# Starting both halves of the first layer's keys together, with two GpSimd clips placed ahead of a layer norm

## The edit

Layer 0's keys begin with a step KF for each of the first two depth tiles, which does both halves (c = 0, then 1); then follow half 0 and half 1 of the second slab, half 0 of the third, the turn of x, half 0 of the fourth; half 0 is then normed, x's rows are multiplied, and half 1 is finished over all four row tiles. The loads follow that order: x now comes behind six slabs instead of four. The clips of FFN slabs 5 and 6 stand ahead of the second LN in GpSimd's order, and the wait for the finished xn is gone. The last product's columns are cut 512, 384, 128 instead of 384, 384, 256. All places of splits are new (the lists are left out here), and slab 7's clip on VectorE moves from place 412 to 399.

```diff
-UP_COLS = (slice(0, 384), slice(384, 768), slice(768, HID))
+UP_COLS = (slice(0, 512), slice(512, 896), slice(896, HID))
...
+    for m in range(2):
+        multiply(("wk0", m, 0), "KF", m)
+    multiply(("wk0", 0, 1), "KV", "k", 0, 1)
+    multiply(("wk0", 1, 1), "KV", "k", 1, 1)
+    multiply(("wk0", 0, 2), "KV", "k", 0, 2)
+    turn_x(0)
+    multiply(("wk0", 0, 3), "KV", "k", 0, 3)
+    normed_keys(0, range(CT))
+    for i in range(PAIRS):
+        multiply(("wk0", 0, i), "KX", 0, i)
+    put("KN", 0, CT)
+    put("KS", 0, CT)
+    for i in range(2):
+        multiply(("wk0", 1, i), "KX", 1, i)
+    turned_keys(0, range(2))
+    multiply(("wk0", 1, 2), "KV", "k", 1, 2)
+    turned_keys(0, range(2, KVT))
+    multiply(("wk0", 1, 3), "KV", "k", 1, 3)
+    normed_keys(1, range(KVT))
...
+    put("WP", 5)
+    put("WP", 6)
     put("LN", 1)
     put("XN", 1)
-    for k in range(5, KS - 1):
-        put("WP", k)
...
 CLIPS_AT = (
-    412,
+    399,
 )
...
+            for m in range(2):
+                sp.dma_start(raw_of(ring[m])[:, 0:BANK], source(ring[m])[:, 0:BANK]).then_inc(first_loaded[m], 16)
+                load_context(m)
+            for m in range(2):
+                sp.dma_start(raw_of(ring[m])[:, BANK:SLAB], source(ring[m])[:, BANK:SLAB]).then_inc(loaded[m], 16)
+            load(2)
+            load_context(2)
+            load_context(3)
+            load(3)
+            load(4)
+            load_context(4)
+            load_context(5)
+            load(5)
+            load_context(6)
+            load_context(7)
             sp.dma_start(x_sb[:], io["x"]).then_inc(x_loaded, 16)
...
-                    if e[1] == 5:
-                        pool.wait_ge(x_spread, 2)
...
+                elif e[0] == "KF":
+
+                    m = e[1]
+                    for c in range(2):
+                        if m == 0:
+                            pe.wait_ge(first_low, c + 1)
+                        else:
+                            wait_split(pe, ("wk0", c, 0))
+                        if c == 0:
+                            pe.wait_ge(c_low, m + 1)
+                        for t in range(CT):
+                            done = product(KV_BANKS["k", c][t][0:CR, :], [tile(t, hl, m) for hl in range(2)], slab_tile(("wk0", c, 0), m, BANK), m == 0, False)
+                    done.then_inc(multiplied, 1)
```

## The program it belongs to

```python
x = x + tanh(g_xattn[0]) * L0_xattn(layernorm(x), ctx, Wq, Wk, Wv, Wo, q_norm_w, k_norm_w)  # 32 heads, 8 kv heads, dim 128
x = x + tanh(g_ffn[0])   * L0_ffn(layernorm(x), weight)                                      # clipped to +-448, [1024, 1024]
x = x + tanh(g_xattn[1]) * L1_xattn(layernorm(x), ctx, Wq, Wk, Wv, Wo)                       # 16 heads, 4 kv heads, dim 96
x = x + tanh(g_ffn[1])   * L1_ffn(layernorm(x), A, B, Wr, br)                                # 8 experts of rank 16

def L0_xattn(latents, context, ...):          # latents 112 x 1024, context 375 x 1024 per core
    kv = concatenate([context, latents], axis=1)
    k = rms_norm((kv @ Wk).reshape(...), k_norm_w)
    v = (kv @ Wv).reshape(...)
    q = rms_norm((latents @ Wq).reshape(...), q_norm_w)
    return softmax(q k^T / sqrt(128)) v @ Wo

def L0_ffn(x, weight):
    x_scale = 448 / max(max|x|, EPS);  w_scale = 448 / max(max|weight|, EPS)
    return clip(x * x_scale) @ clip(weight * w_scale) / (x_scale * w_scale)
```

## Baseline

| what | us |
|---|---|
| time, median of 3 (lowest) | 381.16 (380.4) |
| profiled execution, its time | 381.31 |
| its span, slowest of 8 cores | 379.4 |
| TensorE / VectorE / ScalarE / GpSimd busy | 367.3 / 298.3 / 249.9 / 67.8 |
| TensorE waits for a slab's low part at layer 0 keys | 3.2 in 2, longest 2.7 |
| TensorE waits for a low part of the FFN's weight | 1.3 in 1 |
| FFN slabs 5, 6, 7: issued from; median issue to landing | 254.21; 6.4 |
| VectorE step that takes the LN root in the FFN, start | 265.84 |
| xn of the FFN, second half done | 268.35 |

### Its profile

One profiled execution on the slowest core, in us unless ns is written; L12 is line 12 of the kernel. 1 busy time (PEld: TensorE's weight loads), 2 busy tenths in 40 slices (PEclk: granted clock), 3 DMA queues, 4 the chain that ended last, 5 costly groups with the idle time before them and its releaser, 6 DMA issues.

```text
span 379.4 us, 5155 instructions; the slowest of 8 cores (376.9 to 379.4 us)
## 1 busy us (share of the span) xinstructions
PE 367.3 (97%) x1861; PEld 302.6 (80%) x1861; DVE 298.3 (79%) x450; ACT 249.9 (66%) x425; POOL 67.8 (18%) x50
## 2 busy tenths in 40 slices
PE   7899999999999999999999999999988999999995
PEld 6687777887778787878787878988967997887774
DVE  1658647649877798989898989796799979889785
ACT  2626523254684889798898795962573888898941
POOL 1003114000301010101181435831711000000000
PEclk9899999999999999999999999999999999999999
DMA  7992723367951995989997667875910995956001
GB/s 176 282 340 80 250 82 105 111 229 182 308 172 18 335 292 175 279 221 315 268 318 190 228 159 244 218 202 171 287 40 0 232 294 182 220 184 212 0 1 50
DMA packets 23082, 72.57 MB, mean 191 GB/s; under 512 B 2640, under 2 KB 4000, under 8 KB 23056
## 3 DMA queue, kind: packets, MB, share of 16 engines
q1 hardware_dynamic: 23056, 72.24, 63.8%
HBM read 71.77 MB, written 0.46 MB: 190 GB/s over the span
## 4 chain that ended last, share of the span: by engine, by line
PE 76%; DVE 10%; ACT 8%; DMA 2%; issue 1%; POOL 1%; SPq 0%; DVEq 0%; ACTq 0%
PE bank L675 16%; PE bank L676 16%; PE bank L677 16%; PE bank L855 5%; PE bank L686 4%; PE bank L682 4%; PE bank L683 4%; PE bank L875 3%; PE bank L872 2%; DVE w_lo L1121 2%; PE bank L873 2%; ACT probs L1068 2%; DMA c_raw<-ctxT 2%; ACT probs L1072 2%; DVE wf_lo_values L1139 1%
## 5 line engine op out<-in xcount | busy, mean ns | idle before, releaser
L1121 DVE TENSOR_TENSOR w_lo<-w_raw,w_hi 128x1024 fp32r<-128x1024 f32 (+3 forms) x128 | 140.0, 1128 | 22.0 <-ACT w_hi L1018 17.6
L1018 ACT ACTIVATE w_hi<-w_raw 128x1024 fp32r<-128x1024 f32 (+3 forms) x127 | 121.3, 989 | 27.6 <-DMA w_raw<-wq 9.7
L675 PE MATMUL bank<-w_hi,xT 128*112 128x512 f32 (+1 forms) x148 | 55.7, 376 | 0.0
L677 PE MATMUL bank<-w_hi,xT 128*112 128x512 f32 (+1 forms) x148 | 55.6, 376 | 0.0
L676 PE MATMUL bank<-w_lo,xT 128*112 128x512 f32 (+1 forms) x144 | 54.0, 375 | 0.0
L675 PE MATMUL bank<-w_hi,cT 128*125 128x512 f32 (+1 forms) x120 | 47.4, 395 | 2.7 <-DVE w_lo L1121 2.7
L676 PE MATMUL bank<-w_lo,cT 128*125 128x512 f32 (+1 forms) x120 | 46.7, 389 | 0.0
L677 PE MATMUL bank<-w_hi,cT 128*125 128x512 f32 (+1 forms) x120 | 46.5, 388 | 0.0
L1068 ACT ACTIVATE probs<-bank,nmax 112x487 f32<-112x487 f32 x48 | 31.4, 667 | 5.3 <-DVE nmax L1272 5.0
L665 POOL TENSOR_SCALAR probs<-probs,rinv 112x487 f32<-112x487 f32 x12 | 8.3, 689 | 129.5 <-DVE rinv L1277 129.5
L677 PEld LDWEIGHTS bank<-w_hi,xT 128*112 128x112 f32 x148 | 25.8, 174 | 5.8
(11 more groups left out here) (173 smaller groups left out, 690.2 us busy)
## 6 DMA issues: line engine op xcount, KB each, us to landing
w_raw<-wo SPq DMA_DIRECT2D x44, 512.0 KB, 6.9
w_raw<-wq SPq DMA_DIRECT2D x32, 512.0 KB, 7.0
w_raw<-wq SPq DMA_DIRECT2D x16, 384.0 KB, 6.9
w_raw<-wv SPq DMA_DIRECT2D x8, 512.0 KB, 5.9
w_raw<-wf SPq DMA_DIRECT2D x8, 512.0 KB, 5.9
w_raw<-wk SPq DMA_DIRECT2D x7, 512.0 KB, 11.6
w_raw<-wv SPq DMA_DIRECT2D x8, 384.0 KB, 4.7
wf_raw_values<-wf SPq DMA_DIRECT2D x5, 512.0 KB, 6.4
```

Source lines behind the costliest of these rows:

```text
L675: pe.matmul(out, stat[0], mov[0], start=start, stop=False)
L677: return pe.matmul(out, stat[1], mov[0], start=False, stop=stop)
L1018: act.activation(high_of(slab)[:, begun:], raw_of(slab)[:, begun:], ACT.Copy).then_inc(w_high, 1)
L1121: return dve.tensor_tensor(out, raw, f32(high), ALU.subtract)
```

## Timing with the edit

Change in run time: +4.3%.

The changed kernel took 397.21 us (median), the kernel before 380.66 us in the same comparison: ratio 1.0429, 95% interval [1.0411, 1.0448], slower. The forecast was 377.7 us. The clock of single pairs of cores fell in some runs of either kernel; the ratios given here leave out the runs in which one die stood back behind the other.

What follows compares the result with a forecast made beforehand. TensorE was taken to bound the kernel, busy for 367.3 of 379.4 us. The terms summed to 380.9 - 2.7 (start) - 0.5 (FFN) = 377.7 us, range 375.0 to 381.5.

Steps and rivals of the forecast that it cites:

- the short half-clock stretch: Start, right after the early wait: granted clock 0.64 for 4.8 us, estimated 1.7 us lost; about half expected back.
- the early wait: Start: TensorE waits 2.70 us until 11.16 us for the second context tile; most of it expected back.
- the ways to the other side: Strongest: root held the full 4 us, TensorE 3 us at the turn, x costs 2 us; about 382.5 us.
- The start: Layer 0's start: 3.3 us back from wait and clock, against some 0.6 us at the turn of x; net 2.7 us less.
- the 3.4 us reckoned: Start: x stands 1.0 MB later in the load queue, some 3.4 us at 313 GB/s.
- the worst case: The strongest way to the other side, about 382.5 us; x costs 2 us at the start in it.
- The 2.70 us: Start: TensorE's wait until 11.16 us, as the second context tile landed only at 9.35 us.
- The wait of 1.28 us: FFN: TensorE waits for a slab's low half behind two GpSimd clips; clipped earlier it should go, 1.3 us won.
- 0.8 us was booked: Second LN: its root, now behind the clips, may slip 1 to 4 us; 0.8 us booked as lost.
- 0.5 was booked: FFN and its LN: 1.3 us won and 0.8 us lost, entered in the sum as 0.5 us less.
- The last tiles: End of the kernel: booked as zero.
- the base of 380.9 us: The time from which the forecast subtracted its terms.

## Looking back

### Why the prediction was wrong

**The main cause of 397.21 us is TensorE's clock.** From about 12 to 175 us the granted clock was 0.81, a level between the full and the half clock, on all eight cores of the profiled run, and 512-column products started 0.26 us apart instead of 0.23. Of the two profiled executions of the same program, the one with this stretch reached the first product of the last step at 389.12 us and the one without it at 372.59 us: 16.5 us, and all of it is there by layer 0's last attention group. The table gives TensorE's start of each step, mean of the eight cores, read from the traces.

| step | before | changed, clock 0.81 | changed, clock 1.00 | changed, one split later |
|---|---|---|---|---|
| first scores of layer 0 | 101.33 | 110.91 | 101.57 | 99.67 |
| scores of its last group | 232.43 | 249.63 | 233.08 | 231.16 |
| turn of x in the FFN | 268.15 | 287.32 | 270.62 | 268.74 |
| turn of x behind the FFN | 288.61 | 306.48 | 289.76 | 287.89 |
| last product begins | 372.97 | 389.12 | 372.59 | 370.77 |

The prediction added up waits and took the clock for 1.00 outside the short half-clock stretch behind the early wait. That step failed: a term of 16.5 us was not in the sum, nor among the ways to the other side. With the clock at 1.00 the forecast of 377.7 us would have missed too: the changed kernel then took 382.9 and 383.8 us in two comparisons, above the range's upper end of 381.5.

**What set the stretch off is open.** In the first comparison 20 of 24 pairs of cores (six runs) fell with the changed kernel, all four pairs in each of the three runs behind the ratio of 1.0429, while five of the six runs of the kernel before took 380.3 to 381.2 us (the sixth 421.0). In two later comparisons, on one chip, the same changed kernel fell in 5 of 76 pairs. The kernel before falls too: in 8 of 228 pairs of the three later comparisons, and with one pair fallen it took 397.5 and 398.1 us. So neither the stretch nor its price is the changed kernel's own. A break of TensorE put back near 10 us did not prevent it (5 of 36 pairs in one variant), and the kernel before with its break filled by 18 more products, unbroken from 7 us, did not bring it (0 of 32). So an unbroken start is neither needed for the fall nor enough for it in those later runs; whether it is what counts under the conditions of the first timing was not tried, as these did not come back. Nor is it shown whether the first timing differed by its chip or by its moment. What is shown is what the stretch costs, not its trigger, and not that the change brought it.

**The start was mis-sized through one place in VectorE's order.** Expected there: 2.7 us less, with x's statistics "near 24.5 us" and a turn that holds TensorE "some 0.6 us". With the clock at 1.00, layer 0's first scores began 0.24 us later than before (101.57 against 101.33). The early wait did vanish, and x did land 3.2 us later than before (mean of eight cores, 23.46 against 20.26 us), close to the 3.4 us reckoned. But its statistics began only at 27.32 us, since the split of a seventh slab, which landed at 25.6 us on the slowest core, stood ahead of them in VectorE's order. On every core VectorE first stood idle for that slab, 1.1 to 2.4 us. TensorE waited 1.94 us at the turn of x (mean of eight cores), and two cores then had the half clock. With that one split behind x the wait fell to 0.20 us, the scores began at 99.67 us, 1.7 us sooner than before, and the kernel took 379.2 us against 383.8 us unaltered, on one chip with the kernel before at 380.8 us. The step that failed is the one that let the landing of x set its statistics; what stood ahead of them on their own engine was not looked up. A loss of 2 us from x had been priced only as part of the worst case. The Trainium skill (TensorE: Matmul & The Clock Gate, "Architectural detail: the array is 16× 32×32, not 1× 128×128") has ScalarE and VectorE as strict first-in, first-out queues; the 3.9 us between landing and start (27.32 - 23.46) agree.

**The loss at the start was also read from one core.** The 2.70 us and the half clock belong to the slowest core of the profile before; the other seven waited 0.4 to 2.3 us at that point (three of them about 1 us more a little later), and only one more had the half clock. The slowest core sets the time, but the forecast had all eight move alike.

**The FFN went better than forecast, the step ahead of it worse.** The wait of 1.28 us for the low part of the FFN's weight vanished, as expected. GpSimd's root for the layer norm slipped behind both clips, for which 0.8 us was booked, but the turn waited only 0.23 and 0.26 us: VectorE's own maximum over xn ended at 286.44 us, after the root (285.62 us), on the slowest core of the profiled run. From turn to turn the stage took 19.14 us against 20.46 (288.61 - 268.15): 1.3 us less, where 0.5 was booked. Not foreseen was the new wait of 1.64 us for the low half of oT, layer 0's last attention output, behind five splits of 4.96 us in VectorE's order, in the step before: from the last group's scores to the turn 37.54 us against 35.72. Layer 1 then took 1.5 us off (82.83 against 84.36 us from the turn to the last product); its cause was not looked for.

**What is left at the full clock is the slowest core.** In the profiled execution, the quickest of its nine, the mean core ended where it had ended before (spans of 377.96 and 378.01 us). But the half clock behind the late turn of x hits some cores of a run and not others, and the slowest one sets the time. Five cores of one profiled run and two of another show that stretch, 3.4 us long, and their mean clock over the run is 0.995 to 0.996. In the runs of the two later comparisons without a fall, 62 of 120 cores have a mean clock of 0.996 or less, against 27 of 272 with the kernel before; these cores take 380.2 us in the mean, the others 377.4. So the slowest core of a run takes 381.4 and 381.6 us in the mean, against 379.0 and 378.9 with the kernel before; with the one split behind x no core has that clock, and the slowest takes 377.5.

**The last tiles** were booked as zero and not tried by themselves. From the first product of the last step to the end of the span the mean core took 5.4 us against 5.0 before, so they did not gain.

**Two sums of the forecast do not come out.** The way to the other side (the root 3 us late at the turn, x 2 us late at the start) gives 380.9 - 3.3 + 2.0 - 1.3 + 3.0 = 381.3 us by its own terms, not 382.5. And the base of 380.9 us stands in no table: the kernel before had a median of 381.16 us at the time and took 380.66 us in the comparison. Neither changes the outcome.

### What to carry to other kernels

When a load is moved, read the queue of the engine that takes it, not only the landing: a piece of work with a later arrival placed ahead of it holds it back, and a single place of one split was worth 4.6 us here. Ask of a removed wait where the next one stands; here it moved from 9 to 29 us and took the half clock with it. And where TensorE is busy for 97% of the span, look at the granted clock of every core before explaining a difference, and time the unaltered kernel again, at another time and on another chip, before searching the code for it.

### What the runs showed of the hardware that was not expected

The clock went to 0.81 for 161 to 163 us early in a kernel and returned to 1.00 while TensorE stayed as busy. It falls by pairs of cores: in none of the 133 executions with the clocks of all cores on record did one core of a pair fall without the other, and one run of the changed kernel with the early break put back had clocks of 0.924 and 0.924 on cores 0 and 1 (spans 397.1 and 395.6 us) and 0.994 or more on the other six (376.8 to 379.8 us). Products of 512 columns take 13% longer (0.263 against 0.232 us apart), less than the 23% that the ratio of clocks alone would give (1 / 0.81). In the stretches at 0.50 they lie 0.427 us apart. Pitch times granted clock is thus 0.214 us at both lower levels and 0.232 us at the full one, so at the full clock something besides the clock sets the pitch; what it is no run here shows. And one program showed the stretch on 20 of 24 pairs of cores in one comparison and on 5 of 76 in later ones.
